# Two attention layers on eight cores: all q stacks kept, projections and NF4 maxima in other places

**Profile.** The page is one execution under the profiler, slowest core; times in us unless marked ns, Lnnn a source line. Parts: engine busy times, 40 slices in busy tenths (PEclk is TensorE's granted clock), DMA queues, the critical chain, the costliest instruction groups (busy, mean ns, idle before and its releaser), DMA issues. The chain is left out here.

```text
span 654.2 us, 9576 instructions; the slowest of 8 cores (639.8 to 654.2 us)
## 1 busy us (share of the span) xinstructions
PE 502.4 (77%) x3683; PEld 241.4 (37%) x3683; DVE 458.3 (70%) x729; ACT 266.9 (41%) x648; POOL 174.4 (27%) x147
## 2 busy tenths in 40 slices
PE   2675969789469778887887799997366668759997
PEld 1232424433224333333333344444133334324544
DVE  6159755665499999999999990262359469636656
ACT  4130625454506535653555366121525445712111
POOL 3500011000532244324422442011642547300000
PEclk9977868889769999899989998887666566798999
DMA  8520000000201111011100001000745404200000
GB/s 252 203 96 1 3 26 6 23 3 1 66 0 34 32 34 32 2 33 32 32 2 1 0 1 49 24 25 11 221 134 155 141 14 131 65 1 1 1 17 17
DMA packets 19694, 31.42 MB, mean 48 GB/s; under 512 B 3392, under 2 KB 9152, under 8 KB 19392
## 3 DMA queue, kind: packets, MB, share of 16 engines
q1 hardware_dynamic: 19648, 30.80, 15.1%
HBM read 26.63 MB, written 0.52 MB: 42 GB/s over the span
## 5 line engine op out<-in xcount | busy, mean ns | idle before, releaser
L1087 DVE TENSOR_SCALAR nf_over<-nf_vn 128x1536 f16<-128x1536 f32 x150 | 167.8, 1151 | 0.0
L1097 PE MATMUL score<-nf_over,nf_diag 128*128 128x512 f16 x450 | 116.6, 396 | 29.1 <-DVE nf_over L1087 25.8
L660 DVE TENSOR_REDUCE a_Mx<-score 128x2 f32<-128x256 f32 (+2 forms) x96 | 80.9, 864 | 53.1 <-PE score L791 52.8
L636 ACT ACTIVATE a_PT<-score 128x1024 f32<-128x1024 f32 (+2 forms) x80 | 64.5, 810 | 121.0 <-PE score L791 120.8
L1097 PEld LDWEIGHTS score<-nf_over,nf_diag 128*128 128x128 f16 x450 | 40.5, 101 | 91.7 <-DVE nf_over L1087 45.8
L805 PE MATMUL score<-a_Kst,a_Qst 48*128 48x128 f16 (+2 forms) x192 | 35.2, 373 | 37.8 <-DMA a_Kst<-a_ks 21.0
L1175 POOL TENSOR_TENSOR nf_dq_lo<-nf_dq,nf_dq_hi 128x1024 f16<-128x1024 f32 x11 | 27.4, 2490 | 91.0 <-ACT nf_dq_hi L1368 91.0
L819 PE MATMUL score<-a_Qst,a_Kst 50*128 50x128 f16 (+5 forms) x256 | 35.2, 306 | 19.8 <-DVE a_Mx L660 8.3
L835 PE MATMUL turn<-a_PT,a_V 128*32 128x128 f32 (+5 forms) x512 | 39.8, 425 | 0.7 <-DVE ao L708 0.7
L1363 ACT ACTIVATE nf_dq<-score,nf_am 128x64 f32<-128x64 f32 x176 | 37.2, 362 | 3.2 <-PEq L469 1.9
L1738 PE MATMUL score<-dq_unit,f_xt_hi 128*128 128x512 f16 (+1 forms) x128 | 35.2, 363 | 1.5 <-DVE f_xt_lo L1670 1.5
(11 more groups left out here) (221 smaller groups left out, 1071.9 us busy)
## 6 DMA issues: line engine op xcount, KB each, us to landing
nf_raw<-in_w SPq DMA_DIRECT2D x11, 512.0 KB, 3.7
dq_unit<-in_w SPq DMA_DIRECT2D x5, 1024.0 KB, 10.2
nf_w<-in_w SPq DMA_DIRECT2D x1, 2816.0 KB, 17.3
w_raw<-in_wqkv SPq DMA_DIRECT2D x4, 512.0 KB, 9.0
xres<-in_w SPq DMA_DIRECT2D x2, 1024.0 KB, 6.8
ao<-in_w SPq DMA_DIRECT2D x2, 1024.0 KB, 7.9
a_Qst<-a_qs SPq DMA_DIRECT2D x24, 64.0 KB, 2.6
nf_vn<-in_wqkv SPq DMA_DIRECT2D x4, 384.0 KB, 3.4
```

Of the source, the lines that this page charges most:

```text
L636: act.activation(PT[hh][:, :, chunk_at[c]:chunk_at[c] + chunk_n[c]], score[pair_of["T", s, hh, c]][:, :, 0:chunk_n[c]], ACT.Exp, scale=sca ...
L660: dve.tensor_reduce(Mx[:, u, :, e, qt], score[pair_of["S", g, hh, t]][:, :, s_at[qt]:s_at[qt] + KEYS * (qt + 1)], AX.X, ALU.max).then_inc( ...
L1087: dve.tensor_scalar(over[n % len(over)], unit.vn[i % 2][:, :], NF4_BOUNDS[k], NF4_STEPS[k][0], ALU.is_le if k < NF4.index(0.0) else ALU.is ...
L1097: prod = pe.matmul(self.bank(i, c)[:, :], self.diag[:, at + part, :], over[n % len(over)][:, c * 512:(c + 1) * 512], start=(k == 0 and par ...
```

**Old kernel.**

| | before |
|---|---|
| time, median of 3 (lowest, highest) | 653.28 us (648.46, 653.63) |
| the profiled execution: time, span of its slowest core | 656.0 us, 654.2 us |
| busy share of the span: PE, DVE, ACT, POOL | 77%, 70%, 41%, 27% |
| layer 0: 24 projection matmuls of 128x512 (q and k of group 1) on PE | 29.36 to 36.4 us |
| layer 0: first score matmul; first transposed score matmul | 41.09 us; 65.3 us |
| layer 0: first NF4 comparison into a borrowed `Qst` (DVE L1087, slot 3) | 138.02 us |
| layer 1: first projection; first score matmul; last transposed score matmul | 456.18 us; 480.31 us; 573.1 us |
| granted PE clock in 30 to 45, 45 to 60, 75 to 95, 475 to 490 us | 0.73, 0.73, 0.83, 0.62 |

**Computes.**

```python
x = x + L0_attn(layernorm(x))   # q, k, v with bias, 32 q heads, 16 kv heads, head dim 16, causal softmax
x = x + L0_ffn(layernorm(x))    # silu gate, up, down; weights 1376x512 quantised to NF4 in blocks of 64
x = x + L1_attn(layernorm(x))   # 32 q heads, 8 kv heads, rope on q and k, causal softmax, then @ Wo
x = x + L1_ffn(layernorm(x))    # block-scaled weights 1792x512, activations quantised per 128 columns

# either attention
scores = q @ k.T * scale                      # per head, causal
out = softmax(scores, axis=-1) @ v

# NF4 weights
absmax = max(abs(w.reshape(-1, 64)), axis=1)
w_dq = NF4_CODE[searchsorted(bounds, w / absmax)] * absmax
```

**Modification.** Each head group gets its own `Qst` and `qs` buffer, and q32 two buffers. All projections of q and k of groups 0 and 1 and of v come ahead of slot -1's scores, with v right behind group 0's; layer 1 projects k before q. Groups 2 and 3 of q are projected, evacuated and stacked in slot -1. Group 0's stack is issued by two queues, SyncE's and ScalarE's, k ahead of q. Layer 1's rotation (rope) of q and k is done on VectorE alone. The NF4 maxima of w3 go from slot -1 to slot 0, their inverse and the first `prepare` to slot 1, the second `prepare` to slot 2, and GpSimd's `normalise` one slot later. The NF4 products of slot 3 borrow four buffers in place of three.

```diff
@@ buffers
-                NQB = 3
-                Qst = [sb(ctx, n_(f"Qst{i}"), [P, HH, TQ], F16) for i in range(NQB)]
+                Qst = [sb(ctx, n_(f"Qst{i}"), [P, HH, TQ], F16) for i in range(NG)]
...
-                side.borrow([w[:, :, :].rearrange("p h n -> p (h n)") for w in (Qst[1], Qst[2], Kst[0])] if NKG > 1 else [],
+                side.borrow([w[:, :, :].rearrange("p h n -> p (h n)") for w in (*Qst[0:NG - 1], Kst[0])] if NKG > 1 else [],
                             s_st, (NG - 1) * HH * NCH)
...
+                AT_QUERY = (NCH + 2, SUB - 2)
...
+                def stack(e, g, f):
+
+                    if g == 0:
+                        e.wait_ge(s_init, N_INIT)
+                    if k_new(g):
+                        e.wait_ge(s_kd, g + 1)
...
+                    e.wait_ge(s_qd, g + 1)
+                    for r, k in enumerate(Q_TERMS):
+                        e.dma_start(Qst[g][64 * f + r * HD:64 * f + (r + 1) * HD, :, :],
+                                    qs[g][f * 64:(f + 1) * 64, k, :]).then_inc(s_stack[f][g], 16)
@@ SyncE
-                        stack(0)
-                        stack(1)
+                        stack(sp, 0, 0)
+                        stack(sp, 1, 0)
+                        stack(sp, 1, 1)
                         side.sync(sp, -2)
                         for s in range(-1, NG):
+                            if s < 0:
+                                stack(sp, 2, 0)
+                                stack(sp, 2, 1)
                             if s >= 0:
                                 rows(s, 1)
                             if s + 1 < NG:
                                 rows(s + 1, 0)
-                            if 0 <= s and s + 2 < NG:
-                                stack(s + 2)
+                            if s < 0:
+                                stack(sp, 3, 0)
+                                stack(sp, 3, 1)
                             side.sync(sp, s)
@@ GpSimd
                         side.pool(pool, -2)
+                        low(2)
+                        low(3)
                         side.pool(pool, -1)
@@ ScalarE
+                        high_k(0)
+                        high_q(0)
+                        stack(act, 0, 1)
+                        evac_q(1)
...
+                                    if s == -1 and n in AT_QUERY:
+                                        evac_q(2 + AT_QUERY.index(n))
+                                        high_q(2 + AT_QUERY.index(n))
@@ VectorE
+                            link = Chain(dve, s_rot, 2 * g)
+                            dve.wait_ge(s_e, g + 1)
+                            link(dve.tensor_tensor(a[:, :], a[:, :], cos_t[:, :], ALU.mult), False)
                             dve.wait_ge(s_sw, 4 * (g + 1))
...
+                            link(dve.tensor_tensor(sw[:, :], sw[:, :], sin_t[:, :], ALU.mult))
+                            dve.tensor_tensor(a[:, :], a[:, :], sw[:, :], ALU.add).then_inc(s_out, 1)
...
+                        rotate_k(0)
+                        rotate_q(0)
+                        low(0, s_kb, s_kd, k32, ks[0])
+                        low(0, s_qb, s_qd, q32[0], qs[0])
+                        for i in range(NKG):
+                            values(i)
@@ TensorE
-                        def values_fill():
-
-                            v = itertools.chain(*[project_v(i) for i in range(NKG)])
+                        def queries():
+
+                            q = itertools.chain(project(2, 0), project(3, 0))
                             for n in range(SUB):
-                                do(v, (2, 1, 1)[n % 3] if NCH == 3 else 2)
+                                do(q, 3 if NCH == 3 else 4)
...
+                        for i in range(NKG):
+                            do(project_v(i))
+                        do(project(1, 0))
+                        if NKG > 1:
+                            do(project(1, 1))
                         pe.wait_ge(s_init, N_INIT)
                         for s in range(-1, NG + 1):
-                            work = values_fill() if s < 0 else fill(s)
+                            work = queries() if s < 0 else fill(s)
@@ PrepareNF4
-                if s == -1 and h < 4:
-                    self.w3_in.absmax(dve, h)
-                if s == -1 and h == 4:
+                if s == 0 and h % 2:
+                    self.w3_in.absmax(dve, h // 2)
+                if s == 1 and h == 0:
                     self.w3_in.inverse(dve)
-                if s == -1 and h == 6:
-                    self.prepare(dve, 0)
-                if s == 1 and h == 0:
-                    self.prepare(dve, 1)
+                if s in (1, 2) and h == 2:
+                    self.prepare(dve, s - 1)
...
-                if s in (0, 1):
-                    self.w12_in.normalise(pool, s, self.w3_in)
+                if s in (1, 2):
+                    self.w12_in.normalise(pool, s - 1, self.w3_in)
```

More of the change, by code:

```diff
@@ L377, in attention @@
                 V = sb(ctx, n_("V"), [P, NKG, QT, GH, 32])
-                q32, k32 = sb(ctx, n_("q32"), [P, TQ]), sb(ctx, n_("k32"), [P, T])
-                qs = [sb(ctx, n_(f"qs{i}"), [P, 2, TQ], F16) for i in range(2)]
+                q32, k32 = [sb(ctx, n_(f"q32_{i}"), [P, TQ]) for i in range(2)], sb(ctx, n_("k32"), [P, T])
+                qs = [sb(ctx, n_(f"qs{i}"), [P, 2, TQ], F16) for i in range(NG)]
                 ks = [sb(ctx, n_(f"ks{i}"), [P, 2, T], F16) for i in range(NKG)]
@@ L386, in attention @@
                     cos_q, sin_q, cos_k, sin_k = [sb(ctx, n_(f"rope{i}"), [P, n]) for i, n in enumerate((TQ, TQ, T, T))]
-                    qr, kr = sb(ctx, n_("qr"), [P, TQ]), sb(ctx, n_("kr"), [P, T])
-                    qsw, ksw = sb(ctx, n_("qsw"), [P, TQ]), sb(ctx, n_("ksw"), [P, T])
+                    qsw, ksw = [sb(ctx, n_(f"qsw{i}"), [P, TQ]) for i in range(2)], sb(ctx, n_("ksw"), [P, T])
                 if bias is not None:
@@ L401, in attention @@
                 else:
-                    s_qe, s_ke, s_qsw, s_ksw, s_qrc, s_krc, s_qrs, s_krs = [both("a_" + k) for k in (
-                        "qe", "ke", "qsw_d", "ksw_d", "qrc", "krc", "qrs", "krs")]
-                s_stack = [[both(f"a_stack{f}{i}") for i in range(NQB)] for f in range(2)]
+                    s_qe, s_ke, s_qsw, s_ksw, s_qrot, s_krot = [both("a_" + k) for k in (
+                        "qe", "ke", "qsw_d", "ksw_d", "qrot", "krot")]
+                s_stack = [[both(f"a_stack{f}{i}") for i in range(NG)] for f in range(2)]
                 s_rows = [both(f"a_rows{u}") for u in range(2)]
-                side.borrow([w[:, :, :].rearrange("p h n -> p (h n)") for w in (Qst[1], Qst[2], Kst[0])] if NKG > 1 else [],
+                side.borrow([w[:, :, :].rearrange("p h n -> p (h n)") for w in (*Qst[0:NG - 1], Kst[0])] if NKG > 1 else [],
                             s_st, (NG - 1) * HH * NCH)
@@ L411, in attention @@
                 K_DMAS = len(K_TERMS) * (1 if NKG > 1 else 2)
-                def stacked(g):
-                    return sum(16 * (len(Q_TERMS) + (K_DMAS if k_new(i) else 0)) for i in range(g % NQB, g + 1, NQB))
+                stacked = lambda g: 16 * (len(Q_TERMS) + (K_DMAS if k_new(g) else 0))
                 N_ROWS = 16 * MROWS * 2
@@ L442, in read @@
                     return s_exp, (g * HH + hh) * NCH + t + 1
-                uses = [("q", 0), ("k", 0), ("q", 1)] + ([("k", 1)] if NKG > 1 else [])
-                uses += [("v", i) for i in range(NKG)] + [("tm", 0, 0)]
+                first = [("q", 0), ("k", 0)] if NKG > 1 else [("k", 0), ("q", 0)]
+                uses = first + [("v", i) for i in range(NKG)] + [("q", 1)] + ([("k", 1)] if NKG > 1 else [])
+                uses += [("q", 2), ("q", 3), ("tm", 0, 0)]
                 for s in range(NG + 1):
                     uses += [("tm", s, 1)] if s < NG else []
-                    uses += [("back", s - 1, 0)] if s else []
-                    uses += [("q", s + 2)] if s + 2 < NG else []
-                    uses += [("av", s - 1, 1)] if s else []
+                    uses += [("back", s - 1, 0), ("av", s - 1, 1)] if s else []
                     uses += [("tm", s + 1, 0)] if s + 1 < NG else []
@@ L467, in taken @@
                     return {"tm": (s_mc, 2 * n), "av": (s_oe, n), "back": (s_norm, 3 * n)}[kind]
+                def stack(e, g, f):
[3 more added lines that the diff above has]
+                        e.wait_ge(s_kd, g + 1)
+                        for r, k in enumerate(K_TERMS):
+                            to = Kst[g][64 * f + r * HD:64 * f + (r + 1) * HD, :, :]
+                            if NKG > 1:
+                                e.dma_start(to, ks[g][f * 64:(f + 1) * 64, k, :]).then_inc(s_stack[f][g], 16)
+                            else:
+                                for a in range(2):
+                                    e.dma_start(to[:, 2 * a:2 * a + 2, :], ks[g][a * 64 + f:(a + 1) * 64:2, k, :]).then_inc(s_stack[f][g], 16)
```

(96 more changed lines are left out.)

41 lines of the change are left out of this document (12 added, 29 removed).

**Forecast.** The prediction took VectorE to limit layer 0's slot -1 and TensorE to wait for the first stacks in both layers. Gains of 7 us in layer 0, and 5 and 1 us in layer 1, made 13 us: 640.5 us, range 632 to 650.

**Outcome.** New time over old: 0.9626, so faster.

| | before | after |
|---|---|---|
| time, median of 3 (lowest, highest) | 653.28 us (648.46, 653.63) | 627.23 us (626.62, 628.46) |
| ratio of after to before, 95% interval | | 0.9626 (0.9554 to 0.9699) |
| profiled execution: span of the slowest core, of the fastest | 654.2, 639.8 us | 625.4, 619.7 us |
| granted TensorE clock, lowest and highest core | 0.854, 0.896 | 0.883, 0.898 |

The change made the kernel 26 us faster by the medians and 3.7% by the ratio, where 12.8 us (640.5 us) had been forecast. Beside the kernel before on another chip of the same kind, the changed kernel measured 635.74 us against 649.56 us, ratio 0.9796 (0.9773 to 0.9819): 13.8 us. Of the 12.2 us between the two gains, 3.7 us are the kernel before (653.28 against 649.56 us) and 8.5 us the changed kernel.

The account below looks back on a forecast made before the run.

Parts of the forecast that it names:

- The sum: Both attentions: layer 0 gains 7 us, layer 1's start 5 us, its slots 1 us; 13 us in all, so 640.5 us.
- q out of slots 0 and 1 gives perhaps 3 us, less 2 us: Layer 1's attention: q's evacuation, rotation and stacks leaving slots 0 and 1 save 3 us, slot -1 pays 2: 1 us.
- 3 us kept of 7 us of TensorE's work in layer 0: Layer 0, slots 0 and 1: each loses a q projection of about 3.5 us but takes NF4 work; 3 us kept.
- Slot -1 of layer 0: Without the NF4 maxima on VectorE, its limit, the slot falls to TensorE's pace, about 17.5 us: 6.7 us less.
- The start of layer 0: TensorE projects v before slot -1, which starts near 43.5 us, 2.4 us later, the wait for the first stack filled.
- The start of layer 1: K first, nine DMAs on each queue, last landing near 475 us, v done inside TensorE's wait: 5 us less.
- The feared lower clock for denser work: Part of the way to 655 us: denser TensorE work is granted a lower clock; no chance of its own given.
- The other side that was feared: VectorE's 11 us return in slots 0 to 2, with busy DMA engines and lower clock: 655 us; slower by over 1%: 0.05.

**Why the prediction was wrong.**

The main cause of the measured gain is the place of q's groups 2 and 3. Before, their projection, evacuation and stacks ran inside slots 0 and 1, and TensorE stood still for each stack ahead of the next slot's first score matmul: 3.85 and 3.80 us in layer 0, 4.43 and 3.85 us in layer 1, 15.93 us in all. With only that part of the change undone the kernel took 651.12 us, ratio 1.0016 (0.9995 to 1.0037) to the kernel before, where the changed kernel has 0.9626 and, on a second chip, 0.9796. Its fastest core took 633.1 us, against 638.9 us in the kernel before on the same chip and 618.8 and 621.5 us in the changed one on two others (medians): by that, 12 to 14 of 17 to 20 us are q's place.

- The sum. 13 us were forecast, 640.5 us in a range of 632 to 650; 627.23 us were measured, 26 us less. Direction and the stages named were right, the size was half. On the second chip the same code gained 13.8 us (635.74 against 649.56 us), which would have lain in the range; that is luck and no merit of the sum, since its terms were off in both directions, as follows.
- The step that failed: "q out of slots 0 and 1 gives perhaps 3 us, less 2 us" in layer 1, and 3 us kept of 7 us of TensorE's work in layer 0, where the NF4 work came in. It priced the work that leaves the slots and put the wait for the stacks at nothing. Undoing q's place cost 5.3 to 7.2 us in layer 0's attention, in the median of the cores, and 7.0 us in layer 1's on the four cores at the higher clock (129.0 against 122.0 us), where the forecast had 3 and 1 us. In the kernel before each stack waited for the end of a chain (projection, ScalarE, VectorE, GpSimd) and stood behind the rows of maxima in SyncE's queue; the two ended within 0.3 us of each other. With all of q's work in slot -1 and only the stacks issued behind the rows again, the kernel took 640.92 us against 635.74 us on one chip, with 8.3 us of waits in layer 1 (8.3 us in the kernel before) and 2.7 us in layer 0; by the fastest core that cost 8.1 us. So the place in the queue is enough for layer 1's wait. What is left, some 3 to 6 us by the fastest core, is q's matmuls and the PSUM banks (TensorE's output memory) that they share with the transposed maxima (a wait of 2.3 us on ScalarE's swaps in layer 1), and was not taken apart further.
- Slot -1 of layer 0, 6.7 us forecast, as VectorE's load would fall to TensorE's pace, 17.5 us. The slot fell from 24.9 to 12.2 us on all cores. VectorE still set the pace, 12.17 us busy, almost all of it row maxima, and TensorE was busy 8.93 us at a granted clock of 1.00; the 17.5 us had been read from rows at 0.73. But the move of the NF4 maxima gained nothing: with them alone put back, slot -1 took 24.5 us, slots 0 to 2 took 56.3 in place of 70.0 us, and layer 0's attention ended at 157.4 us, against 161.4 and 159.5 us. VectorE's work was only shifted, and the rows of maxima for slot 0 came 5.0 us late behind the stacks. The forecast counted the term as one that stays; it came out at nothing, or 2 to 4 us the other way.
- The start of layer 0, forecast at 2.4 us later: the first maxima came at 44.4 us, 42.0 before, the same by luck. The forecast took it from TensorE, which was ready at 41.66 us (41.09 before), at a clock of 0.89 in that stretch; VectorE's queue held the low parts of group 1 ahead of the maxima.
- The start of layer 1, forecast at 5 us less with k first and two queues: 24.1 us from first projection to first score matmul before, 19.3 us after, 4.8 us less on the slowest cores, and 23.6 to 19.9 us in the median. The size held. What k first, the two queues and the rotation on VectorE gave each was not tried. The Trainium skill, DMA: Bandwidth & Descriptors, section "Issuing engines are not separate DMA queues", says that starting transfers from several engines saves only the sequencer's time of issuing. The trace agrees: ScalarE's queue issued its nine from 450.59 to 456.21 us beside SyncE's, where 18 had taken 11.4 us on one queue, and the wait still ended with a transfer of q's stack. Here the issuing was no small part, 0.62 us each.
- The clock. The range took no account of what one core more or less is granted. The slowest core decides, and layer 1's feed-forward took 72 to 74 us on some cores and 77 to 81 us on others, in pairs: in the changed kernel's run on the second chip the first had 1.00 from 568 to 584 us and the others 0.81. The kernel before had four such cores in its profiled execution and the changed kernel none, then six on the second chip. With the new attention in layer 1 alone there were four, in layer 0 alone two, so no one part of the change was shown to govern it. But on the two later chips the kernel before had a mean clock under 0.875 on one of 192 cores and the changed kernel on 12 of 24, so the new code may call for it there. The feared lower clock for denser work is thus neither shown nor ruled out. Of the 26 us some 16 to 20 are the schedule: the fastest core went from 639.8 to 619.7 us; the two cores of the kernel before with the higher clock took 641.8 and 639.8 us and the median core of the changed kernel 624.4 us; on the second chip the fastest core went from 638.3 to 621.5 us. The rest is this clock and how far it drew out the slowest core.
- The other side that was feared, VectorE's 11 us coming back whole in later slots, did happen. It did no harm to the end, since slots 0 to 2 lost q's waits at the same time: 71.2 us before, 70.0 us after, 56.3 us with the NF4 maxima left in slot -1.

**What to carry to other kernels.**

When work is moved out of a stage, price the wait at the end of its chain (here 3.8 to 4.4 us for each group, ahead of the first matmul that reads the stack), not only its busy time, and look what else stands ahead of it in the same queue and what it will stand ahead of; a wait that the profile puts down to "issue" may be that of a DMA whose queue's row ends just before. Work that an engine must do in any case gains nothing by moving between stages that are each near that engine's pace: compare the sum of the slots, not the one slot that gets short. For a program judged by its slowest of eight cores, look at each core's stages before crediting a change with the last per cent.

**What the runs showed of the hardware.**

- TensorE's clock can stay at 0.81 on a pair of cores. Two cores with the same instructions and TensorE busy 8.00 of 8 us were granted 0.81 and 1.00 in the same stretch, and the difference of 6 to 7 us over the tail came and went with pairs of cores (0 and 1, 2 and 3, 4 and 5, 6 and 7). In the kernel before it caught cores 6 and 7 in layer 0's feed-forward, which took 276.2 us there and 267 to 269 us on the others. Core 6, then core 5, busy for the whole stretch, with 40 and 48 matmuls (columns as above):

```profile
410.00:420.00 10.00, 10.00 (x40) 4.16 (x39) 2.03 (x2) 2.69 (x4) 1.16 (x1) 0.81 0.00 0
410.00:420.00 10.00, 10.00 (x48) 4.54 (x47) 3.75 (x6) 2.10 (x3) 1.46 (x2) 1.00 0.14 39
```

  The spacing of 128x512 matmuls in the trace before was 0.43 us at a granted clock of 0.50 (1.2 GHz) and 0.22 us at 1.00 (2.4 GHz). That is what the Trainium skill gives, TensorE: Matmul & The Clock Gate, section "Back-to-back issue gap", by its formulas for a single matmul's gap at N = 512. Part 1 of that page ("The HAM clock gate") states under "Seeing it yourself" a current limiter that takes a whole die to 13/16 of the clock. The trace agrees in the size, 0.81, and not in the reach: of the four cores of one die of the changed kernel on the second chip, 4 and 5 were at 0.81 from 568 to 584 us and 6 and 7 at 1.00. What sets it off in these kernels stays open.
- Small transfers wait behind large ones. In layer 1 the rows of maxima for slot 0 (`a_msp`, issued from 479.89 us) followed two loads of 1 MB each, and TensorE waited for them. SyncE's queue after, and TensorE's wait:

```profile
478.73 0.57 SPq L1479 DMA_DIRECT2D xres<-in_w  x1
479.34 0.50 SPq L1479 DMA_DIRECT2D ao<-in_w  x1
479.89 14.78 SPq L502 DMA_DIRECT2D a_Qst<-a_msp  x8
...
488.99 0.40 PE L818 MATMUL score<-a_Qst,a_Kst 50*128 50x256 f16 x2 [7.42 <-DMA a_Qst<-a_msp]
```

Waits for such rows are the largest that the changed kernel has left in layer 1, 15.9 us in the median of the cores. That the loads cause them is read from the order of the queue. With only the stacks issued late, the same loads went out at 472.17 and 472.68 us, 5 us ahead of the rows at 477.65 us, and the waits were 6.2 us against 17.6 us in the changed kernel on that chip; what the loads and what the stack of group 3, then not ahead of the rows either, gave of that was not tried apart.
